# Cross-attention on one core: projections as f16 products of high and low parts, and masked queries by operand rows and a 78th key

## The edit

From block 4 on the query projection, and for all blocks but the last the output projection, are three f16 products of high and low parts: of the weights (scaled by 64, split once), of x (high part on ACT, low part on POOL) and of the attention output (the same). The flag products go. The mask rows are now the raw `eq16`. A count of 77 gives a row `full_t` (32768 for a fully masked query), which two DMA transfers write into two new rows of R; `kb` gets a 78th column and three rows filled once by DMA. The 78th key's value is the projected mean of the context, the exponential has a per-key bias of -32768 on the 78th key, and `q_lo` for all blocks is on DVE and reads PSUM. Three of the eight mask comparisons and more move from POOL to DVE.

```diff
+FULL_ROW = Q_ROW + 3 * DK
+MAX_ROW = FULL_ROW + 1
+BACK_ROW = MAX_ROW + 1
+ROWS = BACK_ROW + 1
...
+            def load_full(m):                                     # SP
+                free_R(m, HALVES - 1)
+                sp.wait_ge(full_ready, m + 1)
+                for row in (FULL_ROW, BACK_ROW):
+                    sp.dma_start(R[m % R_RING][row:row + 1, :, :],
+                                 full_t[m % 2][:, :].unsqueeze(1).to_broadcast([1, HEADS, BLOCK])).then_inc(s_full[m % R_RING], 16)
+            def load_last_row(i):                                 # SP
+                sp.dma_start(kb_flat[FULL_ROW + i:FULL_ROW + i + 1, :].rearrange("p (n k) -> p n k", k=COLS),
+                             last_rows[:, i, :].unsqueeze(1).to_broadcast([1, HEADS * BATCH, COLS])).then_inc(s_last_rows, 16)
...
-            sp.dma_start(kb_flat[MAX_ROW:ROWS, :]..., ones16...).then_inc(tail_ones, 16)
+            load_last_row(0)
             load_k(0, 0)
             load_k(0, 1)
+            load_full(0)
             load_q(0, 0)
             load_q(0, 1)
+            load_last_row(1)
+            load_last_row(2)
...
             for n in range(N):
                 if 1 <= n and n + 2 < N:
                     load_mask(n + 2, 1)
+                    load_full(n + 2)
                     load_q(n + 2, 1)
...
-            def mask_product(m):                                  # POOL; two of them DVE
-                nc.gpsimd.tensor_tensor(mask_t[m % 2][:, :], eq16[m % 2][:, :], not_full[m % 2][0:KEYS, :], ALU.mult)
-            def q_lo(m, e):                                       # POOL
-                nc.gpsimd.tensor_tensor(q16[:, e, 1, :], q32[:, e, :], q16[:, e, 0, :], ALU.subtract)
+            def x_lo(m, t):                                       # POOL
+                nc.gpsimd.tensor_tensor(x16[m % 2][:, 1, t, :], x_t[m % X_RING][:, t, :], x16[m % 2][:, 0, t, :], ALU.subtract)
+            def c_lo(m, v):                                       # POOL
+                nc.gpsimd.tensor_tensor(c16[:, v, 1, :], ctx_e[:, v, :], c16[:, v, 0, :], ALU.subtract)
...
-            def nf(m):                                            # ACT
-                nc.scalar.activation(not_full[m % 2][:, :], work_ps[:, :], ACT.Sign, bias=all_keys[:, :], scale=-1.0)
-            def q_hi(m, e):
-                act.wait_ge(q_scaled, HALVES * m + e + 1)
-                nc.scalar.activation(q16[:, e, 0, :], q32[:, e, :], ACT.Copy)
+            def full(m):                                          # ACT
+                nc.scalar.activation(full_t[m % 2][:, :], work_ps[0:1, :], ACT.Relu, bias=all_but_one[0:1, :])
+            def q_hi(m, e, bank):
+                act.wait_ge(q_done, HALVES * m + e + 1)
+                nc.scalar.activation(q16[:, e, 0, :], bank, ACT.Copy, scale=q_unscale(m))
+            def x_hi(m):
+                nc.scalar.activation(x16[m % 2][:, 0, :, :], x_t[m % X_RING][:, :, :], ACT.Copy)
+            def c_hi(m, v):
+                nc.scalar.activation(c16[:, v, 0, :], ctx_e[:, v, :], ACT.Copy)
+            def w_hi(w16, w_t, s_w):
+                nc.scalar.activation(w16[:, 0, :, :], w_t[:, :, :], ACT.Copy, scale=WSCALE)
...
-            def q_scale(m, e, bank):                              # DVE
-                nc.vector.tensor_tensor(q32[:, e, :], bank, not_full[m % 2][:, :], ALU.mult)
+            def q_lo(m, e, bank):                                 # DVE
+                dve.wait_ge(q_high, HALVES * m + e + 1)
+                nc.vector.scalar_tensor_tensor(out=q16[:, e, 1, :], in0=bank, scalar=q_unscale(m), in1=q16[:, e, 0, :], ...)
+            def sum_ctx():                                        # once
+                nc.vector.tensor_reduce(ctx_sum[:, :, :], ctx_tb[:, :, :, 0:KEYS], AX.X, ALU.add)
+            def eq_late(m):                                       # DVE: blocks 5, 6, 7; in place of POOL's eq
+                nc.vector.tensor_scalar(eq16[m % 2][:, :], mask_i[m % 2][:, :], 1.0, BIG, ALU.is_equal, ALU.mult)
...
             def project_q(m, e, bank):                            # PE
+                if m >= SPLIT_FROM:
+                    parts = [(0, 0), (1, 0), (0, 1)]
+                    for t in range(HALVES):
+                        for of_w, of_x in parts:
+                            last = nc.tensor.matmul(bank, wq16[:, of_w, t, e * P:(e + 1) * P], x16[m % 2][:, of_x, t, :], ...)
...
             def project_out(n, half):
-                        last = nc.tensor.matmul(work_ps[:, i * D:(i + 1) * D], ctx_e[n % 2][:, v, q0:q0 + P], wo_t[:, v, :], ...)
+                    pe.wait_ge(c_low, HALVES * (n + 1))
+                        for of_c, of_w in [(0, 0), (0, 1), (1, 0)]:
+                            last = nc.tensor.matmul(work_ps[:, i * D:(i + 1) * D], c16[:, v, of_c, q0:q0 + P], wo16[:, of_w, v, :], ...)
...
+            pe.wait_ge(s_last_rows, 48)                           # before the first max_unit
```

More of the change, by code:

```diff
@@ L52 @@
 NM_FIRST = 5
-PAIR_KEYS = 2 * KEYS
+PAIR_KEYS = 2 * COLS
+SPLIT_FROM = 4
+WSCALE = 64.0
 LOADS_R = 4
@@ L153, in cross_attention @@
         ctx_n = sb("ctx_n", [P, HALVES, CHUNKS, 32])
-        ctx_e = [sb(f"ctx_e{i}", [P, HALVES, BLOCK]) for i in range(2)]
+        ctx_e = sb("ctx_e", [P, HALVES, BLOCK])
+        c16 = sb("c16", [P, HALVES, 2, BLOCK], F16)
         y = [sb(f"y{i}", [P, TILES, D]) for i in range(Y_RING)]
@@ L393, in _ @@
                                base=0, pattern=[[-1, P]], channel_multiplier=1).then_inc(consts, 1)
-            pool.wait_ge(consts, 4)
+            pool.memset(zero32[:, :], 0.0).then_inc(consts, 1)
+            pool.wait_ge(consts, 5)
             pool.memset(v_all[:, :, :, :], 0.0).then_inc(v_zero, 1)
+            pool.affine_select(out=exp_bias[:, :], in_=zero32[:, :], compare_op=ALU.not_equal, fill=-BIG,
+                               base=-KEYS, pattern=[[0, 1]], channel_multiplier=1).then_inc(consts, 1)
             pool.wait_ge(v_zero, 1)
@@ L486, in _ @@
         def _(act):
-            def nf(m):
+            def full(m):
                 act.wait_ge(count_done, m + 1)
                 if m >= 2:
[L490 to L493, removed]
-            def q_hi(m, e):
-                act.wait_ge(q_scaled, HALVES * m + e + 1)
+                    act.wait_ge(s_full[(m - 2) % R_RING], 32 * ((m - 2) // R_RING + 1))
+                nc.scalar.activation(full_t[m % 2][:, :], work_ps[0:1, :], ACT.Relu, bias=all_but_one[0:1, :]).then_inc(full_ready, 1)
+            def q_hi(m, e, bank):
+                act.wait_ge(q_done, HALVES * m + e + 1)
                 if m > 0:
                     act.wait_ge(s_R[(m - 1) % R_RING][e], loaded_R(m - 1))
-                nc.scalar.activation(q16[:, e, 0, :], q32[:, e, :], ACT.Copy).then_inc(q_high, 1)
+                nc.scalar.activation(q16[:, e, 0, :], bank, ACT.Copy, scale=q_unscale(m)).then_inc(q_high, 1)
+            def x_hi(m):
+                act.wait_ge(s_xt[m % X_RING], 16 * (m // X_RING + 1))
+                if m - 2 >= SPLIT_FROM:
+                    act.wait_ge(q_done, HALVES * (m - 1))
+                nc.scalar.activation(x16[m % 2][:, 0, :, :], x_t[m % X_RING][:, :, :], ACT.Copy).then_inc(x_high, 1)
+            def c_hi(m, v):
+                act.wait_ge(ctx_e_ready, HALVES * m + v + 1)
+                if m > 0:
+                    act.wait_ge(out_done, 2 * m)
+                nc.scalar.activation(c16[:, v, 0, :], ctx_e[:, v, :], ACT.Copy).then_inc(c_high, 1)
+            def w_hi(w16, w_t, s_w):
+                act.wait_ge(s_w, 16)
+                nc.scalar.activation(w16[:, 0, :, :], w_t[:, :, :], ACT.Copy, scale=WSCALE).then_inc(w_high, 1)
             def k_hi(e):
@@ L537, in exp @@
                     act.wait_ge(pv_done, QUADS * (n - 1) + s // 2 + 1)
-                nc.scalar.activation(probs[:, s, :, :], scores_ps[scores_buffer(PAIRS * n + s)[0]][0:KEYS, :, :], ACT.Exp).then_inc(exp_done, 1)
+                nc.scalar.activation(probs[:, s, :, :], scores_ps[scores_buffer(PAIRS * n + s)[0]][0:COLS, :, :], ACT.Exp,
+                                     bias=exp_bias[0:COLS, :]).then_inc(exp_done, 1)
             def apply(m, t):
@@ L550, in _ @@
             act.wait_ge(consts, 2)
-            nc.scalar.activation(warm_sb[:, 0:1], all_keys[:, :], ACT.Sign)
+            nc.scalar.activation(warm_sb[:, 0:1], all_but_one[:, :], ACT.Sign)
             act.dma_start(wv_t[:, :, :], w_v).then_inc(s_wv, 16)
@@ L554, in _ @@
             nc.scalar.activation(ident32[:, :], ident16[:, :], ACT.Copy).then_inc(ident_ready, 1)
-            nf(0)
+            full(0)
             k_hi(0)
             k_hi(1)
-            q_hi(0, 0)
+            q_hi(0, 0, q_ps[0][0])
             act.dma_start(wo_t[:, :, :], w_o).then_inc(s_wo, 16)
-            q_hi(0, 1)
-            nf(1)
+            q_hi(0, 1, q_ps[0][1])
+            full(1)
             v_copy(0)
-            q_hi(1, 0)
+            q_hi(1, 0, q_ps[1][0])
             k_hi_second()
@@ L566, in _ @@
```

(88 more changed lines are left out.)

211 lines of the change are left out of this document (107 added, 104 removed).

## The program it belongs to

```python
# x (4, 1024, 256); ctx (4, 77, 256); mask (4, 1024, 77) int32; 16 heads of 16
q, k, v = split_heads(x @ W_Q.T), split_heads(ctx @ W_K.T), split_heads(ctx @ W_V.T)
scores = einsum('bhqd,bhkd->bhqk', q, k) / sqrt(16)
scores = where(mask[:, None] == 1, -1e9, scores)
p = softmax(scores)                       # a query with all 77 keys masked: 1/77 each
out = concat_heads(einsum('bhqk,bhkd->bhqd', p, v)) @ W_O.T + x
y = layernorm(out, eps=1e-5) * gamma + beta
```

## Where the time went without the edit

| | |
|---|---|
| time, median of 2 runs | 185.85 us (184.31 to 187.4) |
| profiled execution, its own time | 184.49 us |
| its span | 182.7 us |
| granted TensorE clock, mean | 0.992 of 2.4 GHz |
| PE busy | 159.7 us (87%) |
| DVE busy | 137.2 us (75%) |
| POOL busy | 102.3 us (56%) |
| ACT busy | 100.3 us (55%) |
| chain that ended last | PE 58%, DVE 12%, issue 7%, POOL 7%, DMA 6%, ACT 6% |

### Its profile

The page is one execution under the profiler, slowest core; times in us unless marked ns, Lnnn a source line. Parts: engine busy times, 40 slices in busy tenths (PEclk is TensorE's granted clock), DMA queues, the critical chain, the costliest instruction groups (busy, mean ns, idle before and its releaser), DMA issues.

```text
span 182.7 us, 3517 instructions
## 1 busy us (share of the span) xinstructions
PE 159.7 (87%) x1224; PEld 87.0 (48%) x1224; DVE 137.2 (75%) x305; ACT 100.3 (55%) x134; POOL 102.3 (56%) x125
## 2 busy tenths in 40 slices
PE   7897978889579999999999999999899799799830
PEld 7654634443234555455545554455266264164520
DVE  1679756594948579788978897889979985758991
ACT  3233155564265555557755775576758458796400
POOL 7001760341825461449497949754954675895693
PEclk9999999999999999999999999999999999999996
DMA  5969937758747986963696665666642024011205
GB/s 166 381 149 162 257 87 228 197 149 242 184 126 226 292 234 178 266 197 87 180 259 203 196 182 157 173 173 180 162 143 92 4 85 149 1 49 65 118 0 230
DMA packets 21829, 30.17 MB, mean 165 GB/s; under 512 B 3436, under 2 KB 17356, under 8 KB 21812
## 3 DMA queue, kind: packets, MB, share of 16 engines
q1 hardware_dynamic: 20692, 28.19, 53.4%
q10 hardware_dynamic: 1120, 1.76, 3.0%
HBM read 11.28 MB, written 4.19 MB: 85 GB/s over the span
## 4 chain that ended last, share of the span: by engine, by line
PE 58%; DVE 12%; issue 7%; POOL 7%; DMA 6%; ACT 6%; SPq 1%; POOLq 0%; ACTq 0%; DVEq 0%
PE pv_ps L904 13%; PE work_ps L843 11%; PE work_ps L914 11%; PE scores_ps L895 9%; PE max_ps L864 8%; DMA R<-neg_max_t 4%; DVE neg_max L648 4%; PE scores_ps L920 2%; DVE ctx_q L656 2%; DMA R<-q 2%; POOL y L379 2%; ACT probs L538 2%; ACT not_full L492 2%; POOL y L385 1%; DVE R L711 1%
## 5 line engine op out<-in xcount | busy, mean ns | idle before, releaser
L538 ACT ACTIVATE probs<-scores_ps 77x1024 f32<-77x1024 f32 x60 | 60.5, 1017 | 45.4 <-PE scores_ps L895 40.1
L648 DVE TENSOR_REDUCE neg_max<-max_ps 128x6 f16<-128x462 f32 (+1 forms) x84 | 45.5, 566 | 13.6 <-PE max_ps L864 13.4
L864 PEld LDWEIGHTS max_ps<-kb,R 125*128 125x128 f16 x512 | 26.2, 98 | 34.6 <-DVE neg_max L648 17.8
L351 POOL TENSOR_TENSOR q<-q 128x512 f16<-128x512 f32 x14 | 16.2, 1155 | 44.6 <-ACT q L499 44.6
L895 PE MATMUL scores_ps<-R,kb 126*77 126x512 f16 x120 | 36.1, 383 | 2.7 <-DMA R<-neg_max_t 2.7
L864 PE MATMUL max_ps<-kb,R 125*128 125x77 f16 x512 | 31.9, 199 | 4.4 <-DVE neg_max L648 3.4
L904 PE MATMUL pv_ps<-probs,v_all 77*32 77x512 f32 x248 | 33.0, 604 | 2.6 <-ACT probs L538 1.5
L358 POOL TENSOR_TENSOR ctx_n<-ctx_q,rden 128x256 f32<-128x256 f32 x31 | 19.4, 627 | 24.3 <-DVE rden L658 24.1
L656 DVE STREAM_TRANSPOSE ctx_q<-pv_ps 128x512 f32<-128x512 f32 x31 | 22.0, 711 | 9.8 <-PE pv_ps L904 9.4
L914 PE MATMUL work_ps<-wo_t,ctx_e 128*128 128x256 f32 x112 | 27.0, 384 | 0.1
L843 PE MATMUL work_ps<-x_t,wq_t 128*128 128x512 f32 x48 | 23.6, 614 | 0.4
(11 more groups left out here) (90 smaller groups left out, 156.5 us busy)
## 6 DMA issues: line engine op xcount, KB each, us to landing
R<-mask_t SPq DMA_DIRECT2D x12, 616.0 KB
R<-q SPq DMA_DIRECT2D x48, 128.0 KB
x_t<-in_x_cols SPq DMA_DIRECT2D x8, 512.0 KB, 6.0
y<-in_x SPq DMA_DIRECT2D x8, 512.0 KB, 4.5
out<-y SPq DMA_DIRECT2D x7, 512.0 KB, 2.6
mask_i<-in_mask_cols SPq DMA_DIRECT2D x8, 154.0 KB
out<-y ACTq DMA_DIRECT2D x2, 256.0 KB, 2.0
kb<-k SPq DMA_DIRECT2D x12, 38.5 KB, 2.8
```

Of the source, the lines that this page charges most:

```text
L351: nc.gpsimd.tensor_tensor(q16[:, e, 1, :], q32[:, e, :], q16[:, e, 0, :], ALU.subtract).then_inc(q_low, 1)
L538: nc.scalar.activation(probs[:, s, :, :], scores_ps[scores_buffer(PAIRS * n + s)[0]][0:KEYS, :, :], ACT.Exp).then_inc(exp_done, 1)
L648: nc.vector.tensor_reduce(to[:, t, lo:hi], max_ps[u % 2][:, 0:(hi - lo) * KEYS].rearrange("p (h k) -> p h k", k=KEYS), AX.X, ALU.max, nega ...
L864: last = nc.tensor.matmul(max_ps[u % 2][:, (h - lo) * KEYS:(h - lo + 1) * KEYS], R[m % R_RING][0:MAX_ROW, h, t * P:(t + 1) * P], kb[0:MAX_ ...
```

## Measured

The edit cost 4.4% of the run time.

| | before | after |
|---|---|---|
| time, median | 187.15 us (182.4 to 187.68, 10 runs) | 193.13 us (190.27 to 195.13, 11 runs) |
| ratio to before, 95% interval | | 1.0442 (1.0296 to 1.0588) |
| profiled execution: its time, its span | 184.49, 182.7 us | 193.11, 191.3 us |

The kernel is slower by 4.4%. The page of the profile after: part 1 (busy time, share of the span and instructions of each engine), the clock's row of part 2, the chain by engine, and three groups.

What follows compares the result with a forecast made beforehand. TensorE was taken to bound the kernel from 52 to 125 us. Savings of 5 us in four full stages, 1.5 behind and 1 at the maxima's row, less 1 at the start, gave 6.5 us less: 179.5 us, between 174 and 186.

Steps and rivals of the forecast that it cites:

- 1.5 us of the three stages behind: In the three stages after the four full ones: 1.5 us saved, from less TensorE work in the split projections.
- The gain of the middle: In the four full stages: 1.2 us a stage kept of 1.9 us of TensorE work saved, 5 us.
- The price of the products: In the projections: a split query projection, or half a split output projection, costs 1.29 us, for 1.79 and 1.73.
- The start: Before the first maxima: four more transfers at 0.55 us of issue each, against one DVE product less, lose 1 us.
- The term for the maxima's row: TensorE's 7.6 us wait for the maxima's row shrinks by 1 us, as mask transfers no longer wait for the flag.
- The way to the slower side: Stages 1 to 4: shared-bank waits for ACT's copy, a microsecond four times a stage, give 190 us; slower by over 2%: 0.12.

## Review

### Why the prediction was wrong

The forecast was 179.5 us, 6.5 us less; measured were 193.13 us, a ratio of 1.0442. Below, stage n runs from ACT's first exponential of block n to its first of block n+1; block 7 is counted to its last.

**The main cause of the loss is the end of the kernel.** From the first exponential of block 6 to the last of block 7 it takes 34.0 us for 26.9, 7.1 of the 8.6 us between the two profiles. With the output projections of blocks 5 and 6 back as f32 products, POOL's order of the last but one stage put back and the moments of the layer norm moved ahead in the loop, that stretch took 27.3 us and the kernel 183.05 us. Two causes are told apart by the runs that had one of them each: the split of the last two output projections, and the order of POOL's work, in which the change put the moments of block 4 behind a normalisation of block 6.

| POOL's order | last two output projections | stage 6 | block 7 | clock in block 7 |
|---|---|---|---|---|
| of the change | split (the kernel after) | 17.5 | 16.5 | 0.71 |
| put back | split | 16.1 | 16.5 | 0.69 |
| of the change | f32 (the mask part alone) | 17.0 | 12.8 | 0.87 |
| put back | f32 (with the moments ahead) | 15.8 | 11.5 | 1.00 |
| kernel before | f32 | 15.4 | 11.5 | 1.00 |

The mask part alone is the change without any split: operand rows, 78th key, both projections as f32 products. The order costs 1.2 to 1.4 us in stage 6, where ACT had stood 1.25 us for the moments, with or without the split. In block 7 the f32 products alone took back 3.7 us of 5.0, the order alone nothing, and both together all of it. The moments ahead, alone, did not shorten block 7 (17.5 us).

In block 7 of the kernel after, TensorE's clock has fallen by 162 us, before the split projection of block 6. TensorE, which works in order, then stands 1.76 us for the low part, with the next scores behind it, and goes on at half clock to about 172 us: on the chain the projection took 2.72 us for 1.31, the scores behind it 0.85 for 0.43 and the values 1.72 for 0.99, 2.6 us together. How much of the 5.0 us is the wait and how much the clock, no run separates. The subtraction that TensorE waited for stood on POOL behind the moments of block 5 from 163.93 to 165.87 us, though ACT's copy for it had ended at 164.14; no run put it ahead of them. Moving the subtractions of blocks 5 and 6 from POOL to DVE did not help (36.1 us for this stretch, 193.89 us in all).

**The step that failed** is the term "1.5 us of the three stages behind". Stage 5 took 0.7 us less, stage 6 and block 7 took 2.1 and 5.0 more: 6.4 us lost where 1.5 were booked as won. The prediction itself said that TensorE waits for others there, and still booked a gain from TensorE's work. It did not ask for whom TensorE waits. The chain of the kernel before runs through POOL's reciprocal root, normalisation and scaling there:

```profile
135.12 1.04 POOL rstd L370
...
138.57 0.62 POOL ctx_n L358
139.19 1.23 POOL y L379
...
143.14 0.63 POOL ctx_n L358
```

The change gives POOL two subtractions of 1.155 us in each of these stages, where the subtractions and mask products that it removes had already ended (the last began at 117.83 us), and puts them and ACT's copy between the attention output and its projection.

**The gain of the middle was sized about right, and lost by an order.** The prediction counted 1.2 us a stage in four stages, 5 us. Stages 1 to 4 took 72.6 us for 73.4, 0.8 less. With the moments moved ahead of the low part of x on POOL, and nothing else, they took 69.2: 4.2 us less (stages 1 to 5: 83.9 for 88.7). The price of the products was right too: 1.30 and 1.31 us measured where 1.29 was predicted for both. What the prediction missed was not that ACT, DVE and POOL are full; in a stage of 18.2 us ACT was busy 14.7, DVE 15.8, POOL 13.6. It was a ring: ACT waits for POOL's moments, POOL's moments stand behind a subtraction, and that waits for ACT's copy of x. It cost ACT 2.6 us of standing in stage 2 and 2.3 in stage 3, where ACT had not waited for the moments before.

**The start was mis-sized, at 1 us.** By the prediction's own figures four more issues of 0.55 us against one DVE product of 0.64 make 1.6 us. Up to the first exponential of block 1 the loss is 3.0 us in the profile of after, 3.0, 3.1 and 3.5 us in three runs with the same start, and 6.2 in one with more of it at the lower clock; with the mask part alone it is 4.0. The more transfers were on the path: the first maxima waited 3.32 us for the last constant row, where TensorE had waited 0.46 before. But issuing the rows early, which brought the maxima to 18.18 us for 19.96, did not make this stretch shorter (3.2 us lost): the rest of the wait was then for the query rows, and TensorE's clock fell to 0.51. The first exponential alone misleads here. It came at 30.0 us in after, with a granted clock of 1.00 from 18 to 26 us, and at 31.5 in the run with all three edits, whose first maxima began 0.16 us later, with 0.79. In after the clock fell behind it (0.85 and 0.73 from 26 to 34 us), so block 0 was 1.4 us longer there and gave the lead back. How much of the 3 us is DMA, how much clock and how much the new order of work stays open.

**The term for the maxima's row** (1 us less) rested on a misread line: 7.61 us is the time of the transfer. TensorE, which had other work for most of it, stood 2.74 us:

```profile
51.40 0.63 PE L895 MATMUL scores_ps<-R,kb 126*77 126x512 f16 x2 [2.74 <-DMA R<-neg_max_t]
```

In after that wait is gone, and DVE's work stands in its place on the chain: block 0 took 25.1 us for 24.7.

**The way to the slower side** was named with 190 us, but as waits at the shared PSUM bank in stages 1 to 4. Those stages lost nothing in the sum; the loss came at the two ends.

**Not all of the loss is the split's.** With the mask part alone, no product split, the span was 6.9 us above the kernel before (4.0 at the start, 2.9 at the end) and the time 191.84 us. The ratios, 1.0467 and 1.0442, do not tell it apart from the kernel after. Between the two profiles the split adds 1.7 us: 3.7 in block 7 and 0.5 in stage 6, less 1.5 in stages 1 to 5 and 1.0 at the start. So the split is the larger cause in block 7, and only a small part of the loss as a whole; the mask part's start and POOL's order are the rest.

### What to carry to other kernels

Work taken off the bounding engine is worth its time only in the stretches where that engine bounds; where it waits, ask which engine it waits for and what the change gives to that one. A split into high and low parts adds two hops between producer and consumer: in a full stage other work can cover them, in the last blocks here too little did, and an engine that works in order passes the wait on to everything behind it. When several engines gain work, write down for each queue what stands in front of the shortest result that another engine waits for; here a swap of two steps was worth 3.4 us in five stages. And compare starts at a point behind the clock's changes: two profiles of one start differed by 2 us at the first exponential and by 0.5 us at the first of the next block.

### What the runs showed of the hardware

The exponential over 1,024 columns took 1.02 us without and 1.11 us with a bias that is read per partition (medians 1,019 and 1,109 ns; 77 partitions became 78). The Trainium skill, "ScalarE: Activation LUTs", section "What ACT_TABLE_LOAD costs", puts about 93 ns on each such operand; the trace agrees, at 90 ns. It cost nothing that shows: with the mask part alone, stages 1 to 5 took 88.7 us, as before.

TensorE's clock fell to 1.2 GHz at about 162 us of the kernel after, and stayed there for about 10 us, behind a stage in which TensorE had been busy for 12.80 of 17.5 us and in the last of three waits for ACT's exponentials, of 1.29, 1.36 and 0.90 us. It is not the f16 products alone: with the mask part alone, whose projections are f32 products (busy for 13.46 of 17.0 us in that stage), it fell for about 3.4 us, from 164.0 us. With POOL's order put back and the products split (12.72 of 16.1 us) it fell as in after. With both put back (13.26 of 15.8 us) it stayed at 2.4 GHz, as before the change (13.30 of 15.4). The twelve f16 products took 1.31 us at the one level and 2.72 at the other. The Trainium skill, "TensorE: Matmul & The Clock Gate", section "What's actually happening", names these two levels as the only ones and ties them to how busy the engine has been; the trace agrees with the two levels, at a ratio of 2.08.
